# First cross attention of a two-layer transformer: queries projected on token rows and then turned, norms of keys and queries in separate chains, new engine orders

## What was changed

`attention` becomes `cross_attention`, for the two cross attentions alone; code for other blocks, which these calls never ran, is deleted from it. In l0x the query weights are split in high and low parts too, in the first tile, and the turned input is kept as a pair. The queries are projected with the tokens as the stationary operand, which puts tokens on the partitions; ScalarE keeps them in `qr` and squares them, VectorE sums the squares by head, and TensorE turns the kept queries a step later, beside the keys. Scaling the keys moves from the step of their projection to the next one. Turned inputs use another bank than turned probabilities, and the steps of each engine are put in another order. In l1x the turn of the next input waits less, and the last part of the layer norm comes a group later. The diff, cut to its core:

```diff
         return {
-            "wq": Weights(two(a[:, 0:4096])),
+            "wq": Weights(two(a[:, 0:4096]), two(chip.over("X1", 0, 4096)), two(ra(0, 4096))),
...
+    def split_high(g):
+        c = slice(g * GW, (g + 1) * GW)
+        nc.scalar.activation(W["wq"].hi[:, :, c], W["wq"].raw[:, :, c], ACT.Copy)
+        nc.scalar.activation(W["wk"].hi[:, c], W["wk"].raw[:, c], ACT.Copy).then_inc(w_high.sem, 1)
...
         @block.tensor
...
+                def turn_qk():
+                    pe.wait_ge(*q_kept(s))
+                    if on(2):
+                        pe.wait_ge(*qT_ready(s - 1))
+                    for b in range(4):
+                        nc.tensor.transpose(PQT[:, b * P:(b + 1) * P], B.qr[:, b * P:(b + 1) * P], ident[:, :])
+                    pe.wait_ge(*k_ready(s))
+                    if g == 0:
+                        pe.wait_ge(*xT_ready(i + 1))
+                    if on(2):
+                        pe.wait_ge(*kT_ready(s - 1))
+                    for b in range(4):
+                        mm = nc.tensor.transpose(PKT[:, b * P:(b + 1) * P], B.kr[:, b * P:(b + 1) * P], ident[:, :])
+                    mm.then_inc(turned.sem, 1)
...
-                def turn_k():
-                    if on(1) and qn:
                         pe.wait_ge(*q_sq(s))
-                        if on(2):
-                            pe.wait_ge(*q_e(s - 1))
-                        for b in range(4):
-
-                            mm = nc.tensor.matmul(PV[:, b:b + 1], B.qsq[:, b * P:(b + 1) * P], chip.ones[:, 0:1],
-                                                  start=True, stop=True)
...
+                    if first_tile(i):
+                        pe.wait_ge(*w_split(g + 1))
+                    if on(1):
+                        pe.wait_ge(*k_ready(s))
+                    product(nc, PK[:, :], [(B.cT, both(lambda w: w[:, g * GW:(g + 1) * GW], W["wk"]))]).then_inc(k_proj.sem, 1)
+                    if on(1):
                         pe.wait_ge(*q_sq(s))
...
+                    product(nc, PQ[:, :], [(parts(lambda u: u[:, t * P:(t + 1) * P], B.xT),
+                                            both(lambda w: w[:, t, g * GW:(g + 1) * GW], W["wq"]))
+                                           for t in range(KT)]).then_inc(q_proj.sem, 1)
+
+                if qn and on(2):
+                    score()
+                if on(4):
+                    attend()
+                if not qn and on(2):
+                    score()
+                if on(3):
+                    turn_p()
+                if on(5):
+                    output()
+                if qn and on(1):
+                    turn_qk()
+                if on(0):
+                    project()
...
         @block.scalar
...
+                if on(3) and qn:
+                    copy_pT(s)
                 if on(1) and qn:
                     h = (g - 1) % N
                     act.wait_ge(*turned(s))
-                    nc.scalar.activation(B.kT[:, h % 2, :], PT1[:, :], ACT.Copy,
+                    nc.scalar.activation(B.qT[:, h % 2, :], PQT[:, :], ACT.Copy).then_inc(qT_ready.sem, 1)
+                    nc.scalar.activation(B.kT[:, h % 2, :], PKT[:, :], ACT.Copy,
                                          scale=chip.gqk[:, 0:1]).then_inc(kT_ready.sem, 1)
...
+                    nc.scalar.activation(B.ksq[:, :], PK[:, :], ACT.Square).then_inc(k_sq.sem, 1)
+                    act.wait_ge(*q_proj(s + 1))
+                    nc.scalar.activation(B.qr[:, :], PQ[:, :], ACT.Copy).then_inc(q_kept.sem, 1)
+                    if on(1):
+                        act.wait_ge(*q_ss(s))
+                    nc.scalar.activation(B.qsq[:, :], PQ[:, :], ACT.Square).then_inc(q_sq.sem, 1)
...
         @block.vector
...
+            def scale_k(s):
+                dve.wait_ge(*k_rs(s))
+                nc.vector.tensor_tensor(by_head(B.kr[:, :]), by_head(PK[:, :]),
+                                        B.stat_r[:, 0:4].unsqueeze(2).broadcast_to([P, 4, P]), ALU.mult).then_inc(k_ready.sem, 1)
+
+            def sum_q(s):
+                dve.wait_ge(*q_sq(s))
+                nc.vector.tensor_reduce(B.stat[:, 4:8], by_head(B.qsq[:, :]), AX.X, ALU.add).then_inc(q_ss.sem, 1)
+                dve.wait_ge(*q_ss(s))
+                nc.vector.tensor_scalar(B.stat_e[:, 4:8], B.stat[:, 4:8], 1.0 / P, LN_EPS, ALU.mult, ALU.add).then_inc(q_ms.sem, 1)
...
             def step(i, g, on):
                 s = i * N + g
...
+                if qn:
+                    if on(2):
+                        maxima(s, g)
+                    if on(1):
+                        scale_k(s)
+                    if on(4):
+                        low_oT(s, g)
+                    once(i, g, on)
+                    if on(2):
+                        divide(s, i, g)
+                    if on(3):
+                        low_pT(s)
+                    if on(1):
+                        sum_q(s)
+                    if on(0):
+                        sum_k(s)
...
         @block.gpsimd
...
+                if qn and on(1):
+                    pool.wait_ge(*q_ms(s))
+                    nc.gpsimd.tensor_tensor(B.rqs[:, (g - 1) % 2, :], B.stat_e[:, 4:8], chip.mhalf[:, 0:4], ALU.pow).then_inc(q_rs.sem, 1)
+                if qn and on(0):
+                    pool.wait_ge(*k_ms(s + 1))
+                    if on(1):
+                        pool.wait_ge(*k_ready(s))
+                    nc.gpsimd.tensor_tensor(B.stat_r[:, 0:4], B.stat_e[:, 0:4], chip.mhalf[:, 0:4], ALU.pow).then_inc(k_rs.sem, 1)
```

More of the change, by code:

```diff
@@ L239, in attention @@
     parts = lambda f, pair: (f(pair[0]), f(pair[1]))
[L240 to L245, removed]
+    PQ, PK, PQT, PKT, PS, PPT, PO, PY = chip.banks[:8]
     qn = L.qknorm
-    diff = L.name == "l1a"
-    masked = L.name == "l1x"
-    kslots = L.kcols // P
+    masked = not qn
     scale = L.scale
[L251 to L257, removed]
@@ L259, in attention @@
-    loaded = chip.loaded[L.name]
[L260 to L292, removed]
+    ident = chip.ident
+    loaded = chip.loaded[L.name]
+    n_loads = 16 * sum(w.raw is not None and k not in LATE.get(L.name, ()) for k, w in W.items())
+    G = T * N
+    by_head = lambda t: t.rearrange("p (b k) -> p b k", b=4)
+    cT_raw, c_raw = (B.t1k, B.t2k) if qn else (B.cT_raw, B.c_raw)
@@ L300, in load_ctx @@
                 sp.dma_start(buf[:, :], src).then_inc(signal.sem, 16)
-            if L.ctx:
-                load_ctx(0, "ctxT", B.cT_raw, cT_in)
-                load_ctx(0, "ctx", B.c_raw, c_in)
+            load_ctx(0, "ctxT", cT_raw, cT_in)
+            load_ctx(0, "ctx", c_raw, c_in)
             prefetch(sp)
[L306 to L311, removed]
+            with sp.Fori(1, T) as i:
+                sp.wait_ge(*c_staged(i))
+                load_ctx(i, "ctx", c_raw, c_in)
+                sp.wait_ge(*cT_staged(i))
+                load_ctx(i, "ctxT", cT_raw, cT_in)
         @block.tensor
@@ L322, in attend @@
                 def attend():
[L323 to L341, removed]
@@ L343, in score @@
-                def score():
-                    if on(2):
[L346 to L354, removed]
-                        for b in range(4):
[L356 to L373, removed]
@@ L375, in turn_p @@
-                def turn_p(a):
-                    if not on(3):
-                        return
+                    pe.wait_ge(*pT_ready(s - 3))
+                    if on(5):
+                        pe.wait_ge(*oT_ready(s - 4))
+                    if g == 0:
+                        pe.wait_ge(*c_staged(i))
+                    product(nc, PO[:, :], [(B.c, B.pT2)]).then_inc(attended.sem, 1)
+                def score():
+                    h = (g - 2) % N
+                    pe.wait_ge(*qT_ready(s - 1))
+                    if qn:
+                        pe.wait_ge(*kT_ready(s - 1))
+                    elif g == 2:
+                        pe.wait_ge(*cT_staged(i + 1))
+                    if on(3):
+                        pe.wait_ge(*exped(s - 2))
+                    for b in range(4):
+                        kT = B.kT[:, h % 2, b * P:(b + 1) * P] if qn else B.cT32[:, :]
+                        mm = nc.tensor.matmul(PS[:, b * P:(b + 1) * P], B.qT[:, h % 2, b * P:(b + 1) * P], kT,
+                                              start=(qn or b == 0), stop=qn, skip_group_check=True)
+                    if masked:
+                        tile = i if g >= 2 else i - 1
+                        mm = nc.tensor.matmul(PS[:, :].rearrange("p (b k) -> p b k", b=4), chip.ones_b[0:1, :],
+                                              chip.kmask[0:1, tile, :].unsqueeze(1).broadcast_to([1, 4, P]),
+                                              start=False, stop=True, skip_group_check=True)
+                    mm.then_inc(scored.sem, 1)
@@ L389, in turn_p @@
                     mm.then_inc(p_turned.sem, 1)
-                def turn_qk_rope():
-                    if on(1) and L.rope:
```

(186 more changed lines are left out.)

518 lines of the change are left out of this document (95 added, 423 removed).

## The program it belongs to

```python
def _L0_xattn_ref(hidden_states, encoder_hidden_states, Wq, Wk, Wv, Wo, gq, gk):
    def rmsnorm(x, g, eps=EPS):
        var = jnp.mean(jnp.square(x), axis=-1, keepdims=True)
        return x * jax.lax.rsqrt(var + eps) * g
    ...
    q = (hidden_states @ Wq).reshape(B, Sq, H, D)
    k = (encoder_hidden_states @ Wk).reshape(B, Skv, H, D)
    v = (encoder_hidden_states @ Wv).reshape(B, Skv, H, D)
    q = rmsnorm(q, gq)
    k = rmsnorm(k, gk)
    scores = jnp.einsum('bqhd,bkhd->bhqk', q, k) * scale
    attn = jax.nn.softmax(scores, axis=-1)
    out = jnp.einsum('bhqk,bkhd->bqhd', attn, v)
    out = out.reshape(B, Sq, H * D)
    return out @ Wo
```

## The kernel as it stood

| what | value |
|---|---|
| time before, median of 3 runs | 2787.5 us (2785.66 to 2788.72) |
| the profiled execution: its time, its span | 2787.38 us, 2785.6 us |
| busy over the span: TensorE / VectorE / ScalarE / GpSimd | 2327.6 / 1847.3 / 1645.5 / 876.3 us |
| first cross attention, from its first product with the context to its last norm | about 322 to 804 us |
| second cross attention | about 2272 to 2650 us |
| granted TensorE clock, 300 to 345 us, and 345 to 796 us | 0.73, and 1.00 |
| ScalarE copy of one 128x512 bank (L610) | 600 ns |
| VectorE reduction of 128x512 to 128x4 (L826) | 686 ns |
| VectorE addition to the queries' sums of squares, 128x4 (L819) | 153 ns |
| GpSimd power, 128x4 (L942, L945) | 1009 and 1008 ns |

### Profiler output for the unedited kernel

One profiled execution on the slowest core, in us unless ns is written; L12 is line 12 of the kernel. 1 busy time (PEld: TensorE's weight loads), 2 busy tenths in 40 slices (PEclk: granted clock), 3 DMA queues, 4 the chain that ended last, 5 costly groups with the idle time before them and its releaser, 6 DMA issues. The chain is left out here.

```text
span 2785.6 us, 56025 instructions
## 1 busy us (share of the span) xinstructions
PE 2327.6 (84%) x17626; PEld 2001.8 (72%) x17626; DVE 1847.3 (66%) x5088; ACT 1645.5 (59%) x5872; POOL 876.3 (31%) x1072
## 2 busy tenths in 40 slices
PE   2221499999979999999659994899999989999966
PEld 1010499999967888888439994688888879999844
DVE  3876466666667777777587774777777735555543
ACT  3221377777756666666417773788888845555521
POOL 0533333333322222222325553454455200000010
PEclk9555699999989999999859997999999999999988
DMA  5101300000000000000137774111111010000000
GB/s 217 38 21 56 111 5 4 6 4 6 4 1 1 0 0 0 0 0 0 70 119 260 251 246 133 18 18 18 17 17 17 2 39 6 6 6 6 2 0 30
DMA packets 64762, 122.04 MB, mean 44 GB/s; under 512 B 11085, under 2 KB 51312, under 8 KB 62520
## 3 DMA queue, kind: packets, MB, share of 16 engines
q0 software_dynamic: 23568, 63.85, 8.5%
q1 hardware_dynamic: 41128, 57.40, 5.9%
HBM read 99.65 MB, written 24.18 MB: 44 GB/s over the span
## 5 line engine op out<-in xcount | busy, mean ns | idle before, releaser
L1271 ACT ACTIVATE p<-bank,nm 128x128 f32<-128x128 f32 x896 | 317.6, 383 | 68.1 <-DVE nm L1437 68.1
L1589 POOL TENSOR_TENSOR work<-work 128x512 f32<-128x512 f32 x128 | 162.5, 1269 | 542.0 <-DVE work L1423 542.0
L476 PE MATMUL bank<-work,weights_a 128*128 128x128 f32 x2048 | 252.6, 277 | 1.2 <-ACT qko L610 0.7
L476 PEld LDWEIGHTS bank<-work,weights_a 128*128 128x128 f32 x2048 | 247.3, 194 | 7.6 <-ACT qko L610 0.9
L146 PE MATMUL bank<-weights_b_r,qko_r 128*128 128x256 f32 x1536 | 214.5, 289 | 0.0
L1437 DVE TENSOR_REDUCE nm<-bank 128x4 f32<-128x512 f32 x256 | 164.8, 685 | 62.5 <-PE bank L1118 62.5
L1271 ACT ACTIVATION_READ_ACCUMULATOR p<-bank,nm 128x1 f32 x896 | 198.9, 222 | 0.0
L146 PE MATMUL bank<-weights_b_r,xT_hi 128*128 128x256 f32 (+1 forms) x640 | 192.1, 337 | 0.9 <-ACT qko L1260 0.9
L146 PEld LDWEIGHTS bank<-weights_b_r,qko_r 128*128 128x128 f32 x1536 | 191.6, 190 | 0.5 <-DVE qko_r L740 0.4
L146 PE MATMUL bank<-weights_a_r,xT_hi 128*128 128x512 f32 (+1 forms) x384 | 154.6, 403 | 10.7 <-ACT qko L1260 4.6
L1118 PEld LDWEIGHTS bank<-qko 64*128 64x128 f32 x2048 | 124.3, 187 | 52.1 <-issue 50.8
(11 more groups left out here) (431 smaller groups left out, 6765.6 us busy)
## 6 DMA issues: line engine op xcount, KB each, us to landing
moe_out<-work SPq DMA_DIRECT2D x47, 256.0 KB, 2.9
weights_b<-l0a_wg_in SPq DMA_DIRECT2D x1, 2304.0 KB, 10.3
X<-x_in SPq DMA_DIRECT2D x1, 2048.0 KB, 17.5
weights_a<-l0x_wq_in SPq DMA_DIRECT2D x1, 2048.0 KB, 12.1
weights_a<-l0x_wo_in SPq DMA_DIRECT2D x2, 1024.0 KB, 19.0
work<-ctxT_in SPq DMA_DIRECT2D x32, 64.0 KB, 1.8
work<-ctx_in SPq DMA_DIRECT2D x32, 64.0 KB, 1.7
weights_b<-l0f_wq_in SPq DMA_DIRECT2D x1, 2048.0 KB, 8.7
```

The source lines that it names most:

```text
L476: mm = nc.tensor.matmul(PQ[:, b * P:(b + 1) * P], W["wq"].whole[:, t, c], B.xT32[:, t * P:(t + 1) * P], start=(t == 0), stop=(t == KT - 1))
L1271: e = nc.scalar.activation(p_buf(h, a)[:, b * P:(b + 1) * P], PSs[a][:, b * P:(b + 1) * P], ACT.Exp, bias=B.nm[:, j:j + 1], accum_out=B.su ...
L1589: nc.gpsimd.tensor_tensor(B.qr[:, :], B.t1[:, :], B.t2[:, :], ALU.add).then_inc(q_roped.sem, 1)
```

## A guess before measuring

TensorE was taken to bound the first cross attention: 0.65 us less per group, 42 us over 64 groups, less about 10 us for weight splits and new waits, gave 2755 us, range 2744 to 2771.

## Measured

The kernel now needs 1.2% less time.

The changed kernel takes 2751.7 us (median of 4 runs, 2750.32 to 2754.95) against 2787.3 us before: a ratio of 0.9875, 95% interval 0.9859 to 0.989, or 35.6 us less. The profiled spans are 2785.6 us before and 2748.7 us after, 36.9 us apart.

The account below looks back on a forecast made before the run.

Parts of the forecast that it names:

- TensorE sets the pace: First cross attention: TensorE, busy 344.33 of 346 us, bounds the group of about 7.2 us; work removed shortens it.
- the other engines fit: First cross attention, per group: ScalarE about 5.85 us of work and VectorE about 5.4, both within about 6.55 us.
- 0.65 us less TensorE work a group: First cross attention: 0.81 us of products with ones and 0.23 of query projection removed, 0.39 of query turns added.
- About 0.1 us a group of new waits of TensorE: First cross attention: new short waits of TensorE, 6 us in all, taken off the gain.
- 3 or 4 us for splitting the query weights in the first tile: First tile, while the pipeline is filling: splitting the query weights costs 3 or 4 us, taken off the gain.
- The second cross attention does not move: Second cross attention: it keeps its order on TensorE, so its time should not change.
- The strongest way to the other side: First cross attention: ScalarE's 94 us of ring waits stay; group 7.8 us, kernel about 2826 us; chance of slower 0.07.

## Afterwards

### Why the prediction was right

**The main cause.** The group of the first cross attention is as long as TensorE's work in it, 7.26 us before and 6.46 after, with TensorE busy for 377.4 of 377.4 us and 336.0 of 336.0 us over the 13 middle tiles (52 groups). The change takes 0.81 us of products with ones (the sums of the queries' squares, formed on TensorE) and 0.31 us of query projection from a group, adds 0.43 us of query turns, and saves about 0.1 us in the slots of their neighbours. Over 52 groups that is 41.4 us; the filling of the pipeline (from the first staged input to the first residual) gives 4.7 us back.

Two things were needed together. With the products with ones put back into the new kernel, a group grew by 0.90 us and the kernel took 2813.6 us, more than before (2789.4 us beside it): new orders without a lighter TensorE give nothing. With three of the four products left out of the old kernel, which took 0.67 us a group from TensorE, it took 2779.2 us: a lighter TensorE in the old orders gives 10 us, and only 0.14 us a group. With the key scaling alone put back to its old place in the new kernel, it took 2835.0 us. The old orders held a ring (a chain of steps through ScalarE, VectorE and GpSimd that ends where it began) of 7.10 us, hidden right behind TensorE's 7.26. Moving the key scaling a group later was not enough to free the lighter old kernel, which then took 2780.7 us: another ring, of 7.11 us and through TensorE, took the place of the first. In the new kernel nothing longer than 6.46 us is left, so TensorE's lost work comes off the end. How much shorter its rings are was not measured, nor which of its orders besides the key scaling it needs.

**What the forecast said, point by point.** It put the kernel at 2755 us; 2751.7 us were measured.

- *TensorE sets the pace, and work taken from it shortens the group.* Right for the kernel as changed. As a general step it was incomplete: it took for granted that the other engines fit since their busy time does. Their work came out as forecast (ScalarE 5.69 us a group where 5.85 was said, VectorE 5.45 for 5.4). But with fewer products in the old orders ScalarE and VectorE had more spare time than in the new kernel (busy 265 and 243 of 370 us, against 296 and 284 of 336), and that kernel still stopped at 7.12 us a group.
- *0.65 us less TensorE work a group: 0.81 of products with ones and 0.23 of query projection gone, 0.39 of query turns added.* Measured 0.80. The six query products took 1.39 us, not the 1.47 read from the rotary attention, where the first of them follows narrower work and holds TensorE longer (0.31 instead of 0.23 us). The scores fell from 0.89 to 0.81 us in their new place between wide products, and the key projection and key turns by a few hundredths each. Against that the query turns took 0.43 us, 0.04 more than priced. Together these make about the 0.15 us that the sum lacked.
- *About 0.1 us a group of new waits of TensorE, 6 us.* None shows in the 13 middle tiles.
- *3 or 4 us for splitting the query weights in the first tile.* Too little: this term was mis-sized. The filling went from 62.8 to 67.5 us, although its groups are shorter too. With the query weights of only the first group split it took 61.1 us, so the other three splits alone cost 6.4 us by the profiles, 4 to 6 us by the medians. Each is a ScalarE copy of 1.06 us and behind it a VectorE subtraction of 1.22 us, and both stand ahead of the key scaling that TensorE waits for: three times 2.28 is 6.8 us, nearly what was measured.
- *The second cross attention does not move.* Right: it took 357.6 us before and after.
- *The strongest way to the other side: ScalarE's waits come from a ring and stay, so that a group takes 7.8 us.* It did not happen, but such a ring is close by: with the key scaling put back to its old place the group is 7.83 us long. That ring runs through ScalarE, VectorE and GpSimd, by way of the key norm; the 7.8 us were old waits added to new work, and that the two numbers agree is chance.

That the total came out only 3.3 us below the forecast is partly luck, since two errors had opposite signs. The forecast amounts to 29 us less in the 52 middle groups and 3 us less elsewhere (0.55 us a group, and 3.5 for the splits); by the profiles it was 41.4 us less and 4.5 us more.

The eight fp32 products of the old query projection show as 16 entries and hold TensorE 1.70 us, 0.21 us for each of 128 columns, where a split product of 512 columns takes 0.23 us. The Trainium skill, in "FP8 and Floating Point Precision", section "TensorE Precision Notes", says that a true fp32 product goes through the array four times; the trace agrees, since four times 128 columns take about as long here as one pass of 512. Three split products stand in place of four passes; an estimate from that section's count is three quarters of 1.70, or 1.28 us, and 1.39 was measured.

A busy share near 100% did not prove that TensorE was the limit: the old kernel with fewer products shows it busy 360.26 of 370.10 us, 97%, while a ring of other engines set the group. The share also counts too much where TensorE has gaps: with the key scaling put back, the same products as in the new kernel show 351.68 us of busy time instead of 336.00, since the tail of an entry that nothing follows at once counts in full. The Trainium skill, in "Perfetto Trace Analysis", section "Identifying the Most-Contended Engine", warns that the busy share of matmuls is no good measure of how near the engine is to its limit. These runs agree with that warning, though the reason it gives, that pipelined instructions look smaller in the trace, is another than the one seen here.

### What to carry to other kernels

Before counting a saving on the busiest engine, walk each ring once around in the timeline (from an instruction to its next occurrence, by what released it or stood ahead of it in an engine's order) and compare its length with the group: here a ring of 7.10 us stood behind 7.26, so only 0.14 of 0.67 us counted without a new order. Opening one ring can leave another of nearly the same length. A short operation on another engine (here GpSimd's 1.01 us power) is best started a group ahead of its use, so that no engine with in-order work stands waiting for it: in the new kernel that order is worth 81 us, in the old one, where TensorE's own work was longer, nothing. Work moved into a first tile has little other work to hide behind while the pipeline fills: here its steps on two engines added up, and nearly the whole sum was paid.

### What the runs showed of the hardware that was not expected

- What a product costs depends on what stands beside it. A 128x512 split product holds TensorE 0.23 us in a row of its kind and 0.31 us right behind the products with ones, as right behind four turns in the rotary attention (1103.79 to 1104.10 in the kernel before); eight score entries hold 0.89 us between the attended values and the turns, 0.81 between two kinds of wide products.
- With the products with ones put back, the filling grew by 11.6 us (67.5 to 79.1), more than 0.90 us for each of its eight or so groups. The granted clock of that stretch was 0.76 against 0.85, so more of it ran at the lower of the two levels (1.2 and 2.4 GHz), where the split products start 0.43 us apart instead of 0.23 (324.49 and 324.92 us in the kernel after). In its first 41.4 us TensorE was busy for 25.56 us at 0.62. Why the higher level came later there was not tried.
